# Query and key projections one group earlier, scores as one product over 96 stacked rows

### Which function is being tuned?

```python
q = (x @ Wq.T + bq).reshape(B, S, N_HEADS, D_K)
k = (x @ Wk.T + bk).reshape(B, S, N_HEADS, D_K)
v = (x @ Wv.T + bv).reshape(B, S, N_HEADS, D_K)
scores = jnp.einsum('bqhd,bkhd->bhqk', q, k) * SCALE
scores = jnp.where(mask, scores, jnp.float32(-10000.0))
attn = jax.nn.softmax(scores, axis=-1) + jnp.float32(1e-09)
ctx = jnp.einsum('bhqk,bkhd->bqhd', attn, v).reshape(B, S, D_MODEL)
return ctx @ Wo.T + bo
```

### What does the change do?

A fifth stage p is put between e and a: it transposes the normalised rows in slot 0, projects K in slot 2 and Q in slot 4 (now in the bank `b_m`, which also takes the output projection in slot 3) and V in slot 11 as before. The high and low parts of K and Q are written to device memory and read back by nine DMAs into `k_st` and `q_st`, where a pair of heads holds three terms (high by high, high by low, low by high) of 32 rows each, one under the other. A score step is then the mask product and two products of 96 rows by 256 columns. The bias-added residual `hb` gets a second buffer.

```diff
+PAIRS = HEADS // 2
+TERMS = ((0, 0), (0, 1), (1, 0))
...
-        kbd = sb("kbd", [P, 2, GS, KT, HT, SEQ], F32R)
+        q_st = sb("q_st", [P, PAIRS, GT], F32R)
+        k_st = sb("k_st", [P, PAIRS, 2, GT], F32R)
+        q_rows = nc.dram_tensor("q_rows", (2, KT, P, GT), F32, kind="Internal").ap()
+        k_rows = nc.dram_tensor("k_rows", (2, KT, P, GT), F32, kind="Internal").ap()
...
-            def step(e, a, f, c):
+            def step(e, p, a, f, c, odd):
+                if p is not None:
+                    if later(p):
+                        sp.wait_ge(st_ready, at(p - 1, STACK, STACK))
+                    sp.wait_ge(k_ready, at(p, KT, KT))
+                    sp.dma_start(k_rows.rearrange("c t p n -> p (c t) n"),
+                                 kT.rearrange("p c t n -> p (c t) n")).then_inc(k_out, 16)
+                    sp.wait_ge(q_ready, at(p, KT, KT))
+                    sp.dma_start(q_rows.rearrange("c t p n -> p (c t) n"),
+                                 qT[:].bitcast(F32).rearrange("p c t n -> p (c t) n")).then_inc(q_out, 16)
                 if c is not None:
                     sp.wait_ge(out_ready, at(c, 1, 1))
                     sp.dma_start(out[bass.ds(c * GS, GS)].rearrange("s p d -> p s d"), ob).then_inc(out_sent, 16)
...
-                    for j in range(HT):
-                        sp.dma_start(kbd[DK * j:DK * j + DK, :, :, :, j, :].bitcast(F32).rearrange("p c s t n -> p (c s t) n"),
-                                     kT[DK * j:DK * j + DK].rearrange("p c s t n -> p (c s t) n")).then_inc(kbd_ready, 16)
+                if p is not None:
+
+                    if later(p):
+                        sp.wait_ge(s_done, at(p - 1, STEPS, STEPS))
+                    sp.wait_ge(k_out, at(p, 16, 16))
+                    for i, (_, part) in enumerate(TERMS):
+                        for b in range(2):
+                            r = 2 * DK * i + DK * b
+                            sp.dma_start(k_st[r:r + DK, :, b, :].bitcast(F32),
+                                         k_rows[part].rearrange("t (u b r) n -> b r (t u) n", b=2, r=DK)[b]).then_inc(st_ready, 16)
+                    sp.wait_ge(q_out, at(p, 16, 16))
+                    for i, (part, _) in enumerate(TERMS):
+                        r = 2 * DK * i
+                        sp.dma_start(q_st[r:r + 2 * DK].bitcast(F32),
+                                     q_rows[part].rearrange("t (u r) n -> r (t u) n", r=2 * DK)).then_inc(st_ready, 16)
...
             def scores(a, q):
                 s, c = divmod(q, QUADS)
                 if q == 0:
-                    pe.wait_ge(q_ready, at(a, KT, KT))
-                    pe.wait_ge(kbd_ready, at(a, KBD, KBD))
+                    pe.wait_ge(st_ready, at(a, STACK, STACK))
...
                 pe.matmul(b_s[q % 2][:], ident_b[:], mask_b[:].unsqueeze(1).broadcast_to([P, 4, P]), start=True, stop=False)
-                t, heads = c // 2, slice(c % 2 * 4, c % 2 * 4 + 4)
-                m = passes(b_s[q % 2][:], [x[:, t, SEQ * s:SEQ * s + SEQ] for x in qT],
-                           [kbd[:, part, s, t, heads, :].rearrange("p j n -> p (j n)") for part in range(2)], start=False)
+                for i in range(2):
+                    m = pe.matmul(b_s[q % 2][:, GT * i:GT * i + GT], q_st[:, 2 * c + i, SEQ * s:SEQ * s + SEQ],
+                                  k_st[:, 2 * c + i, :, SEQ * s:SEQ * s + SEQ], start=False, stop=(i == 1))
                 m.then_inc(s_done, 1)
...
+                    if p is not None and t == 0:
+                        pe.wait_ge(z_ready, at(p, GS, GS))
+                        if later(p):
+                            pe.wait_ge(v_ready, at(p - 1, 1, 1))
+                        pose(z, b_pt).then_inc(z_posed, 1)
...
+                    if p is not None and t == 2:
+                        pe.wait_ge(zT_ready, at(p, 1, 1))
+                        if later(p):
+                            pe.wait_ge(q_ready, at(p - 1, KT, KT))
+                        if f is not None:
+                            pe.wait_ge(c_mul, at(f, 1, 1))
+                        project(1, b_m).then_inc(k_done, 1)
+                    if p is not None and t == 4:
+                        pe.wait_ge(k_ready, at(p, KT, KT))
+                        if f is not None:
+                            pe.wait_ge(h1_ready, at(f, 1, 1))
+                        project(0, b_m).then_inc(q_done, 1)
...
                         if t == 3:
                             pe.wait_ge(c_ready, at(f, GS * KT, GS * KT))
+                            if p is not None:
+                                pe.wait_ge(k_ready, at(p, KT, KT))
...
                         if t == 5:
                             pe.wait_ge(z2_ready, at(f, GS, GS))
+                            if p is not None:
+                                pe.wait_ge(q_ready, at(p, KT, KT))
                             pose(z2, b_m).then_inc(z2_posed, 1)
...
-                    if e is not None:
-                        if t == 9:
-                            pe.wait_ge(zT_ready, at(e, 1, 1))
-                            if later(e):
-                                pe.wait_ge(exp_done, at(e - 1, 4 * STEPS, 4 * STEPS))
-                            project(1, b_s[1]).then_inc(k_done, 1)
...
-                    if e is not None and t == 9:
-                        project(0, b_s[0]).then_inc(q_done, 1)
```

More of the change, by code:

```diff
@@ L70, in later, with beyond @@
     return not (isinstance(g, int) and g == 0)
+def beyond(g, n):
+    return not (isinstance(g, int) and g < n)
 def build(nc, ids, table, base_pe, gamma, beta, wq, bq, wk, bk, wv, bv, wo, bo,
@@ L149, in build @@
         gi = sb("gi", [P, GS], I32)
-        xe, xn, h, z, hb = (late_view(GS, D) for _ in range(5))
+        xe, xn, h, z, hb_even = (late_view(GS, D) for _ in range(5))
+        hb = [hb_even, sb("hb_odd", [P, GS, D])[:]]
         raw = xe
@@ L155, in build @@
         rs1, rs2, rs3 = (sb(n, [P, GS]) for n in ("rs1", "rs2", "rs3"))
[L157 to L160 removed]
+        zT = pair("zT", [P, KT, GT])
+        qT = sb("qT", [P, 2, KT, GT], F32R)
+        kT = early_view(2, KT, GT)
+        q_st = sb("q_st", [P, PAIRS, GT], F32R)
+        k_st = sb("k_st", [P, PAIRS, 2, GT], F32R)
+        q_rows = nc.dram_tensor("q_rows", (2, KT, P, GT), F32, kind="Internal").ap()
+        k_rows = nc.dram_tensor("k_rows", (2, KT, P, GT), F32, kind="Internal").ap()
         v_s = late_view(GS, D)
@@ L210, in build @@
             "stats2", "mean2", "var2", "rstd2", "z_ready", "hb_ready"))
-        z_posed, zT_hi, zT_ready, k_done, k_hi, k_ready, kbd_ready = (sem(n) for n in (
-            "z_posed", "zT_hi", "zT_ready", "k_done", "k_hi", "k_ready", "kbd_ready"))
-        q_done, q_hi, q_ready = (sem(n) for n in ("q_done", "q_hi", "q_ready"))
+        z_posed, zT_hi, zT_ready, k_done, k_hi, k_ready, k_out, st_ready = (sem(n) for n in (
+            "z_posed", "zT_hi", "zT_ready", "k_done", "k_hi", "k_ready", "k_out", "st_ready"))
+        q_done, q_hi, q_ready, q_out = (sem(n) for n in ("q_done", "q_hi", "q_ready", "q_out"))
         v_done, v_ready, vpad_ready, vs_done, vs_ready = (sem(n) for n in (
@@ L230, in build @@
         ROUTE = 12
-        KBD = 16 * HT
+        STACK = 16 * 3 * len(TERMS)
         W_LOADS = 16 * 28
         def bodies(step, eng):
[L237 to L242, removed]
+            step(0, None, None, None, None, 1)
+            step(1, 0, None, None, None, 0)
+            step(2, 1, 0, None, None, 1)
+            step(3, 2, 1, 0, None, 0)
+            for p in range(3, 3 + (groups - 5) % UNROLL):
+                step(p + 1, p, p - 1, p - 2, p - 3, p % 2)
             with eng.Fori(0, (groups - 5) // UNROLL) as r:
                 for k in range(UNROLL):
[L245 to L250, removed]
+                    first = 3 + (groups - 5) % UNROLL + k
+                    p = r * UNROLL + first
+                    step(p + 1, p, p - 1, p - 2, p - 3, first % 2)
+            step(groups - 1, groups - 2, groups - 3, groups - 4, groups - 5, groups % 2)
+            step(None, groups - 1, groups - 2, groups - 3, groups - 4, (groups - 1) % 2)
+            step(None, None, groups - 1, groups - 2, groups - 3, groups % 2)
+            step(None, None, None, groups - 1, groups - 2, (groups - 1) % 2)
+            step(None, None, None, None, groups - 1, groups % 2)
         def has_next(e):
@@ L308, in _ @@
             pool.memset(p10[:, :, E + 1:E + 2], -2.0).then_inc(consts, 1)
-            pool.memset(kbd[:].bitcast(F32), 0.0).then_inc(consts, 1)
+            pool.memset(k_st[:].bitcast(F32), 0.0).then_inc(consts, 1)
+            pool.memset(q_st[:].bitcast(F32), 0.0).then_inc(consts, 1)
             pool.wait_ge(w_load, W_LOADS)
@@ L352, in scale_h, with residual @@
                     pool.tensor_tensor(h[:], h[:], beta_s[:].unsqueeze(1).broadcast_to([P, GS, D]), ALU.add).then_inc(h_ready, 1)
-            def residual(g):
+            def residual(g, odd):
```

(101 more changed lines are left out.)

34 lines of the change are left out of this document (9 added, 25 removed).

### What did one profiled run look like?

How to read it: one execution, slowest core, us unless ns; L and a number is a source line. 1 busy time by engine, 2 the same in 40 slices (tenths; PEclk the granted TensorE clock), 3 DMA queues, 4 the chain that set the end, 5 groups by cost and what they waited for, 6 DMA issues and landing times.

```text
span 3342.6 us, 79374 instructions
## 1 busy us (share of the span) xinstructions
PE 3011.4 (90%) x25346; PEld 2639.6 (79%) x25346; DVE 2562.7 (77%) x5949; ACT 1792.1 (54%) x6982; POOL 1448.6 (43%) x1938
## 2 busy tenths in 40 slices
PE   0008999999999999999999999999999999999998
PEld 0006888888888888888888888888888888888887
DVE  8986777777777777777777777777777777777774
ACT  1005565556555555555556555555555555555653
POOL 3002454444444444444445444544444444444533
PEclk9998999999999999999999999999999999999999
DMA  8641111111111111111111110111111111110110
GB/s 299 241 153 26 22 22 27 24 23 21 27 24 24 21 27 24 23 22 27 24 22 22 27 24 21 24 27 24 24 21 27 24 23 22 25 26 20 24 21 10
DMA packets 115652, 130.11 MB, mean 39 GB/s; under 512 B 13404, under 2 KB 103660, under 8 KB 115204
## 3 DMA queue, kind: packets, MB, share of 16 engines
q1 hardware_dynamic: 99488, 101.84, 13.3%
q0 software_dynamic: 6144, 16.79, 1.7%
q10 hardware_dynamic: 9572, 5.91, 0.7%
HBM read 74.15 MB, written 16.78 MB: 27 GB/s over the span
## 4 chain that ended last, share of the span: by engine, by line
PE 89%; issue 1%; ACT 1%; DVE 1%; POOL 0%; SPq 0%; DMA 0%; POOLq 0%; DVEq 0%
PE b_g L851 11%; PE b_g L853 9%; PE b_g L852 9%; PE b_pt L884 7%; PE b_s L852 5%; PE b_s L851 5%; PE b_s L853 5%; PE b_y L851 5%; PE b_y L852 5%; PE b_y L853 4%; PE b_ct L900 4%; PE b_s L870 4%; PE b_m L1020 3%; PE b_m L851 2%; PE b_ct L1001 1%
## 5 line engine op out<-in xcount | busy, mean ns | idle before, releaser
L449 ACT ACTIVATE early<-b_s,nm 128x128 f32<-128x128 f32 x2048 | 725.6, 367 | 358.1 <-DVE nm L641 348.0
L371 POOL TENSOR_TENSOR hh_lo<-late,hh_hi 128x256 fp32r<-128x256 f32 x640 | 473.4, 740 | 716.0 <-ACT hh_hi L462 709.6
L851 PE MATMUL b_g<-z2T_hi,gu_w_hi 128*128 128x256 f32 x2560 | 773.9, 302 | 0.0
L853 PE MATMUL b_g<-z2T_hi,gu_w_lo 128*128 128x256 f32 x2560 | 718.1, 281 | 0.0
L852 PE MATMUL b_g<-z2T_lo,gu_w_hi 128*128 128x256 f32 x2560 | 716.0, 280 | 0.0
L367 POOL TENSOR_TENSOR late<-late 128x256 f32<-128x256 f32 x512 | 392.0, 766 | 653.6 <-ACT late L529 332.5
L685 DVE SCALAR_TENSOR_TENSOR late<-late,b_g 128x256 f32<-128x256 f32 x640 | 268.5, 420 | 411.6 <-ACT late L537 409.6
L851 PEld LDWEIGHTS b_g<-z2T_hi,gu_w_hi 128*128 128x128 f32 x2560 | 486.2, 190 | 75.6 <-issue 58.4
L852 PEld LDWEIGHTS b_g<-z2T_lo,gu_w_hi 128*128 128x128 f32 x2560 | 486.1, 190 | 0.0
L853 PEld LDWEIGHTS b_g<-z2T_hi,gu_w_lo 128*128 128x128 f32 x2560 | 484.4, 189 | 0.0
L449 ACT ACTIVATION_READ_ACCUMULATOR early<-b_s,nm 128x1 f32 x2048 | 416.2, 203 | 0.0
(11 more groups left out here) (152 smaller groups left out, 7188.2 us busy)
## 6 DMA issues: line engine op xcount, KB each, us to landing
early<-in_table SPq DMA_DIRECT2D x58, 866.5 KB, 4.2
kbd<-early SPq DMA_DIRECT2D x512, 64.0 KB, 2.5
out<-late SPq DMA_DIRECT2D x64, 256.0 KB, 2.1
late<-in_table,gi POOLq DMA_INDIRECT x128, 2.8
late<-in_down ACTq DMA_DIRECT2D x1, 1024.0 KB
late<-in_gate ACTq DMA_DIRECT2D x2, 512.0 KB
late<-in_up ACTq DMA_DIRECT2D x2, 512.0 KB
late<-in_wq ACTq DMA_DIRECT2D x1, 256.0 KB
```

The lines of the kernel that those rows point to most:

```text
L371: pool.tensor_tensor(hh[1][:, u % HBUF, :], hw[:, u % 2, :], hh[0][:, u % HBUF, :].bitcast(F32), ALU.subtract).then_inc(h_lo, 1)
L449: act.activation(pr[:, q % PRS, j, :], b_s[q % 2][:, SEQ * j:SEQ * j + SEQ], ACT.Exp, bias=nm[:, q, j:j + 1], accum_out=sm[:, s, hd:hd + 1 ...
L851: pe.matmul(dst, lhs[0], rhs[0], start=start, stop=False, **kw)
L853: return pe.matmul(dst, lhs[1], rhs[0], start=False, stop=stop, **kw)
```

### How fast was the old version?

| | |
|---|---|
| time, median of 3 runs | 3343.74 us |
| profiled execution, its own time | 3344.4 us |
| its span | 3342.6 us |
| TensorE (PE) busy | 3011.4 us, 90% |
| VectorE (DVE) busy | 2562.7 us, 77% |
| ScalarE (ACT) busy | 1792.1 us, 54% |
| GpSimd (POOL) busy | 1448.6 us, 43% |
| longest single wait of TensorE (start, the scan of the table) | 227.8 us |
| share of TensorE in the chain that ended last | 89% |
| mean granted TensorE clock | 0.992 |

### Faster or slower?

Change in run time: +2.2%.

The changed kernel took 3416.78 us (median; 3412.54 to 3423.57) against 3343.66 us: a ratio of 1.022, 95% interval 1.0202 to 1.0237. It is 73 us slower, where 3140 us was forecast. The profiled execution took 3412.54 us, with a span of 3410.7 us and a mean granted TensorE clock of 0.984 (0.992 before).

What follows compares the result with a forecast made beforehand. TensorE was taken to bound the kernel: 245 us off the scores and about 10 us for an extra pipeline step make about 3110 us, and 30 us for waits makes 3140 us, between 3100 and 3250.

Steps and rivals of the forecast that it cites:

- two products of 256 columns in place of three of 512: In each score step on TensorE: 0.93 us falls to 0.45 us, eight times in each of 64 groups, 245 us.
- Time taken off TensorE's stream shortens the step, as long as the others follow: In the steady part: TensorE bounds the kernel, busy for all 28.22 us of the first stretch, so its savings shorten the step.
- half a microsecond per group allowed for waits: VectorE 87% busy in the first stretch and bank b_m shared by projections: waits cost 30 us in all.
- The projections cost what they did, only elsewhere: On TensorE: moving the projections to other slots leaves their cost unchanged.
- An extra pipeline step at the ends adds about 10 us: At the kernel's start and end: the added pipeline step costs about 10 us.
- The way to a slower kernel that was named: Re-laying 1.5 MB per group through memory: at half rate TensorE waits 7 us a group, about 3550 us; slower had chance 0.09.

### Why was the prediction wrong?

The main cause: the time taken off TensorE was real but could not arrive, because a second chain of work, through VectorE, ScalarE and GpSimd, is nearly as long as TensorE's own; and the move that came with it cost more than what did arrive. With nothing changed but cheaper scores the kernel took 3302.5 us, 43 us less than before, out of 245 us that TensorE no longer worked. The changed kernel, which has the move as well, is 114 us above that. The profiled executions show where (us; the steps are mean distances between stores of the output, 45 ordinary ones and 13 in which the loop is entered anew):

| kernel | time | first output | ordinary step | step that enters the loop |
|---|---|---|---|---|
| before | 3343.7 | 361.7 | 47.1 | 50.3 |
| cheaper scores, nothing moved | 3302.5 | 358.3 | 46.5 | 49.5 |
| stacked scores and copies, projections of K and Q in their old place | 3357.2 | 379.4 | 46.4 | 52.2 |
| the changed kernel | 3416.8 | 382.2 | 48.0 | 50.7 |

The stacked scores and the copies cost nothing in an ordinary step. The extra pipeline step delays the first output, and the new place of the projections costs 1.5 us in each ordinary step.

- That two products of 256 columns in place of three of 512 take off 0.48 us was right: a score step fell from 0.93 to 0.46 us.
- "Time taken off TensorE's stream shortens the step, as long as the others follow", with half a microsecond per group allowed for waits, is the step that failed, and with it the 3140 us. The others did not follow: with cheaper scores alone the time between outputs fell by 0.6 us on average, not by 3.8 us, and TensorE's idle time in an ordinary step rose from 0.47 to 2.20 us. Its longest new waits there are for VectorE: 47.7 us in all for the rows of one normalisation (4.4 us before) and 40.5 us for copies of the transposed attention weights (0.3 us before). A TensorE busy for the whole stretch hid a second chain of nearly the same length, through VectorE's in-order list and its waits for GpSimd. VectorE's share of 77% did not show it, since the list's waits are not in that share. One link of it was tried: with cheaper scores and GpSimd's 1.26 us sum of residual and bias cut to 0.21 us the kernel took 3267.2 us, another 35 us less. Which links hold the rest was not tried. The Trainium skill, "Perfetto Trace Analysis", section "Identifying the Most-Contended Engine", says to optimise the most contended engine, the one with the highest occupancy, first, and to judge how far TensorE is from its limit by its share of peak arithmetic (MFU) or the busy share of its weight loads, not by that of its products. In the kernel before, TensorE's products were busy 90% of the span, its weight loads 79%, VectorE 77%: the trace agrees that TensorE was the busiest, by weight loads by little, and work on it returned 43 of 245 us.
- "The projections cost what they did, only elsewhere" was wrong: with the scores stacked and the projections put back into their old place the kernel took 3357.2 us, 60 us less than the changed kernel. In their old place, behind the last scores, they kept TensorE at work while VectorE chose the experts; moved away, TensorE waited 86.9 us for the routing weights instead of 3.9 us. In their new place the transposed rows' low part stood in VectorE's list behind a wait of 2.2 us for ScalarE. Each hold hid the other: with other products put in front of the routing wait the kernel took 3400.6 us, with VectorE's wait removed 3415.1 us, with both 3365.3 us, 51 us below the changed kernel. In an ordinary step the two together are worth 0.7 of the 1.5 us that the place costs. A third hold is VectorE's low parts of K and Q: cut to 16 of 256 columns on top of both edits, they gave another 23 us (3342.7 us). What holds the rest was not taken apart.
- The allowance for waits was sized by VectorE's load in the stretch from the first score product to the last, 87% by the forecast. VectorE was busy there for 20.94 of 28.33 us, 74%, and TensorE still waited: the load that was counted is not what set the waits.
- "An extra pipeline step at the ends adds about 10 us" was too small: the first output came 21 us later than before. With the projections left in place it came 21 us later than with cheaper scores alone. Against the same run that kernel loses a further 32 us between the first and last outputs, mostly in the steps that enter the loop anew (52.2 against 49.5 us), in a second gap of TensorE (19.5 us in 13 entries) and under the lower clock behind it; what makes the gap is open.
- The way to a slower kernel that was named, copies that land late, did not happen: TensorE waited for them once, 13.4 us at the start, and the memory traffic in the window in which they landed was 166 GB/s. The kernel became slower by another way, for which half a microsecond per group was allowed: work moved behind waits in VectorE's list, and out of a place where TensorE needed it.

### What carries over to other kernels?

Before paying for a change that lightens the busiest engine, find out how far the next chain is behind it: leave the work out alone and time that. Independent work that sits in front of a wait is not free to move, even if it costs the same elsewhere; look at what would be waited for in its old place. And when undoing one wait brings nothing, look where the idle time went before dropping the theory: two holds of like length must be taken away together.

### What did the runs show of the hardware?

A normalisation on VectorE (two operations with data and result in SBUF) took 2.11 us while GpSimd ran a 1.26 us sum from SBUF, and 0.73 to 0.74 us otherwise; with GpSimd's sum cut to 0.21 us it took 0.74 us in the same place. The Trainium skill, "SBUF — State Buffer", section "Summary: rules for kernel authors", says that of a VectorE operation in its two-port mode and a GpSimd operation the second to issue blocks until the first is done. The trace agrees in kind: VectorE's pair started 0.12 us behind GpSimd's sum and became 1.38 us longer. The trace does not show which mode the pair ran in.

TensorE's clock fell on waits of this size. In the changed kernel with shortened low parts, a wait of 1.62 us and one of 0.47 us closely behind it were followed by a stretch with a granted clock of 0.57 on average, most of it at the lower of the two levels, 1.2 GHz; starts of 256-column products were 0.21 us apart there, where they are 0.12 us at 2.4 GHz. In the step before it the same two waits were 1.25 and 0.47 us, and the clock stayed at 1.00. The step with the lower clock took 49.15 us against 47.30 us: the wait was 0.37 us longer, and TensorE was busy for 45.48 us with as many products as in 44.03 us before. So most of what the longer wait cost was the clock behind it.
